# A decoder of twelve phases: ScalarE makes the attention rows, zeros leave from SyncE, and the capacity phase is reordered

## The diff under test

In the attention phases GpSimd works out minus the mean times the reciprocal deviation by two more products, and ScalarE makes the rows xn from it by activations with a scale and a bias; VectorE's rows_out is gone. In the alibi phase the four zero transfers are issued by SyncE. In the capacity phase the initial sums are written group by group within the loop; in the experts' loop ScalarE and PE take the stages of an iteration in the reverse order, the oldest expert first; and the row buffers are eight, so that seven gathers go ahead. The semaphores' counts follow and are left out here.

```diff
@@ -248,6 +249,10 @@
                     nc.gpsimd.tensor_tensor(rstd[:, 0, :], mv[:, :, 1], rstd[:, 3, :], ALU.add).then_inc(s["pow_step"], 1)
                     pool.wait_ge(s["pow_step"], m + 1)
                     nc.gpsimd.tensor_tensor(rstd[:, 1, :], rstd[:, 0, :], rstd[:, 2, :], ALU.pow).then_inc(s["rstd"], 1)
+                    pool.wait_ge(s["rstd"], m + 1)
+                    nc.gpsimd.tensor_tensor(shift[:, 1, :], mv[:, :, 0], rstd[:, 1, :], ALU.mult).then_inc(s["scaled"], 1)
+                    pool.wait_ge(s["scaled"], m + 1)
+                    nc.gpsimd.tensor_tensor(shift[:, 2, :], shift[:, 1, :], shift[:, 0, :], ALU.mult).then_inc(s["shift"], 1)
 
                 def spread_k(m, par, t):
                     if t == 0:
...
@@ -272,6 +277,7 @@
                 nc.gpsimd.memset(rstd[:, 2, :], -0.5).then_inc(s["set"], 1)
                 nc.gpsimd.memset(rstd[:, 3, :], LN_EPS).then_inc(s["set"], 1)
                 nc.gpsimd.memset(pace[:, :], 0.0).then_inc(s["set"], 1)
+                nc.gpsimd.memset(shift[:, 0, :], -1.0).then_inc(s["set"], 1)
                 pool.wait_ge(s["set"], SET)
                 pool.wait_ge(s["loaded"], LOADED)
 
...
@@ -305,6 +311,14 @@
 
             @block.scalar
             def _(act):
+                def rows_out(m, tiles):
+
+                    act.wait_ge(s["shift"], m + 1)
+                    act.wait_ge(s["xT_in"], m)
+                    for t in tiles:
+                        nc.scalar.activation(xn[:, t, :], x[:, bass.ds(m * TPG + t, 1), :].rearrange("p a d -> p (a d)"), ACT.Identity,
+                                             bias=shift[:, 2, t:t + 1], scale=rstd[:, 1, t:t + 1]).then_inc(s["xn"], 1)
+
                 def rows_in(m):
                     act.wait_ge(s["xT_in"], m + 1)
                     nc.scalar.copy(xnT[:, :], side).then_inc(s["xT_out"], 1)
...
@@ -364,10 +378,12 @@
                 def group(g, par):
                     n = TPG * g
                     if first(g):
+                        rows_out(0, range(TPG))
                         if bias == "dist":
                             act.wait_ge(s["bias_step"], 1)
                             nc.scalar.activation(bias_sb, bias_sb, ACT.Ln).then_inc(s["bias_step"], 1)
                         rows_in(0)
+                        rows_out(1, range(TPG))
                         k_in(0, 0)
                         q_in(0, 0)
                         v_in(0, 0)
@@ -386,6 +402,8 @@
                                 k_in(g + 1, 1 - par)
                             elif t == 1:
                                 v_in(g + 1, 1 - par)
+                        if has(g + 2) and t >= 2:
+                            rows_out(g + 2, (2 * t - 4, 2 * t - 3))
 
                 each_pair(act, group, 2)
 
...
@@ -530,13 +548,6 @@
                         last = nc.vector.bn_aggr(mv[:, t, :], stat[:, t, :])
                     last.then_inc(s["stat"], 1)
 
-                def rows_out(m):
-                    dve.wait_ge(s["rstd"], m + 1)
-                    dve.wait_ge(s["xT_in"], m)
-                    for t in range(TPG):
-                        nc.vector.tensor_scalar(xn[:, t, :], x[:, bass.ds(m * TPG + t, 1), :].rearrange("p a d -> p (a d)"),
-                                                mv[:, t, 0:1], rstd[:, 1, t:t + 1], ALU.subtract, ALU.mult).then_inc(s["xn"], 1)
-
                 def softmax(g, n, t):
                     dve.wait_ge(s["scores"], n + 1)
                     if not (isinstance(n, int) and n < TPG):
...
@@ -606,9 +617,7 @@
                     n = TPG * g
                     if first(g):
                         stats(0)
-                        rows_out(0)
                         stats(1)
-                        rows_out(1)
                         prepare_bias()
                         softmax(0, 0, 0)
                         softmax(0, 1, 1)
...
@@ -623,8 +632,6 @@
                             softmax(g + 1, n + t + 2, t - 2)
                         if t == 1 and has(g + 2):
                             stats(g + 2)
-                        if t == 2 and has(g + 2):
-                            rows_out(g + 2)
                         if t == 2 and not first(g):
                             add_out(g - 1)
                     if final(g):
...
@@ -777,6 +784,13 @@
                                  (slope[:, :], dram["L0_attn_alibi_slope"].unsqueeze(1).to_broadcast([P, 1]))):
                     sp.dma_start(dst, src, allow_slow_non_contiguous=True).then_inc(s["loaded"], 16)
 
+                sp.wait_ge(s["loaded"], 16 * 5)
+                sp.wait_ge(core.cleared, 1)
+                whole = core.sorted.rearrange("(p r) d -> p (r d)", p=P).rearrange("p (a n) -> p a n", n=1024)
+                for n in range(4):
+                    part = whole[:, 21 * n:21 * n + 21, :]
+                    sp.dma_start(part, core.zero[:, :].unsqueeze(1).to_broadcast([P, 21, 1024])).then_inc(core.cleared, 16)
+
             @block.gpsimd
             def _(pool):
                 norm.pool_setup(pool)
...
@@ -787,14 +801,6 @@
 
             @block.scalar
             def _(act):
-
-                act.wait_ge(s["loaded"], 16 * 5)
-                act.wait_ge(core.cleared, 1)
-                whole = core.sorted.rearrange("(p r) d -> p (r d)", p=P).rearrange("p (a n) -> p a n", n=1024)
-                for n in range(4):
-                    part = whole[:, 21 * n:21 * n + 21, :]
-                    act.dma_start(part, core.zero[:, :].unsqueeze(1).to_broadcast([P, 21, 1024])).then_inc(core.cleared, 16)
-
                 def projected(m):
                     act.wait_ge(s["y"], m + 1)
 
...
@@ -2606,9 +2612,6 @@
                                      (tri[:, :, :], dram["c_tri8"]), (number[:, :], dram["c_bit"])):
                         sp.dma_start(dst, src).then_inc(s["loaded"], 16)
 
-                    sp.dma_start(sum_d[0][0:N, :].rearrange("(t p) d -> p t d", p=P), x[:, :, :]).then_inc(s["copied"], 16)
-                    clear = sum_d[1][0:N, :].rearrange("(p r) d -> p (r d)", p=P).rearrange("p (a n) -> p a n", n=1024)
-                    sp.dma_start(clear, core.zero[:, :].unsqueeze(1).to_broadcast([P, N * D // P // 1024, 1024])).then_inc(s["copied"], 16)
                     sp.wait_ge(s["zero"], 1)
                     sp.dma_start(rows_d[N:N + CAP, :], spare[:, :]).then_inc(s["copied"], 16)
                     for n in range(2):
@@ -2627,11 +2630,15 @@
                         out = rows_d[bass.ds(g * GT, GT), D:ROW].rearrange("(t p) n -> p t n", p=P)
                         sp.dma_start(out, wts[:, par, :, :]).then_inc(s[f"weighed{par}"], 16)
 
+                        part = [d[bass.ds(g * GT, GT), :] for d in sum_d]
+                        sp.dma_start(part[0].rearrange("(t p) d -> p t d", p=P), x[:, bass.ds(g * TPG, TPG), :]).then_inc(s["copied"], 16)
+                        sp.dma_start(part[1].rearrange("(p r) d -> p (r d)", p=P), core.zero[:, 0:GT]).then_inc(s["copied"], 16)
+
                     each_pair(sp, group)
                     for par in range(2):
                         sp.wait_ge(s[f"stored{par}"], 16 * GROUPS // 2)
                         sp.wait_ge(s[f"weighed{par}"], 16 * GROUPS // 2)
-                    sp.wait_ge(s["copied"], 80)
+                    sp.wait_ge(s["copied"], 16 * (2 * GROUPS + 3))
                     sp.wait_ge(s["loaded"], 64)
 
                 @block.gpsimd
...
@@ -2769,7 +2776,7 @@
 
 
         ROUNDS = CAP // 8
-        DEPTH = 6
+        DEPTH = 8
         with ExitStack() as ctx:
             sb = lambda n, shape, dt=F32: core.sb(ctx, f"L2f_{n}", shape, dt)
             unit = sb("unit", [E, UNITS])
...
@@ -2834,23 +2841,23 @@
                 @block.scalar
                 def _(act):
                     for i in range(E + 2):
-                        if i < E:
-                            act.wait_ge(s["rowT"], i + 1)
-                            if i > 1:
-                                act.wait_ge(s["gu"], i - 1)
-                            nc.scalar.copy(rowT[:, i % 2, :], bank[:, 2, 0:P]).then_inc(s["rowTc"], 1)
+                        e = i - 2
+                        if 0 <= e:
+                            act.wait_ge(s["hT"], e + 1)
+                            if e > 1:
+                                act.wait_ge(s["y"], e - 1)
+                            nc.scalar.copy(hT[:, e % 2, :], bank[0:FF, 4, 0:P]).then_inc(s["hTc"], 1)
                         e = i - 1
                         if 0 <= e < E:
                             act.wait_ge(s["gu"], e + 1)
                             if e > 1:
                                 act.wait_ge(s["h"], e - 1)
                             nc.scalar.activation(gs[:, e % 2, :], bank[:, 3, 0:FF], ACT.Silu).then_inc(s["gs"], 1)
-                        e = i - 2
-                        if 0 <= e:
-                            act.wait_ge(s["hT"], e + 1)
-                            if e > 1:
```

(53 more changed lines are left out.)

## The program it belongs to

```python
x = x + _L0_attn_ref(_layernorm(x), ...)      # alibi phase
x = x + _L0_xattn_ref(_layernorm(x), ctx, ...) # attention phases: L0x, L1a, L1x, L2x, L3x

def _layernorm(x, axis=-1, eps=1e-05):
    m, v = jnp.mean(x, axis=axis, keepdims=True), jnp.var(x, axis=axis, keepdims=True)
    return (x - m) / jnp.sqrt(v + eps)

def attention(x, ctx):                        # 16 heads of 8
    scores = einsum('bhqd,bhkd->bhqk', q, k) * scale + bias   # L3x has no bias
    return einsum('bhqk,bhkd->bhqd', softmax(scores), v) @ Wo + bo

def _L2_ffn_ref(...):                         # capacity phase: 64 experts, 8 a row, 128 places each
    pos = cumsum(one_hot(topk_idx)) - 1       # place of a row in its expert's buffer
    buf = zeros((E, CAP + 1, h)).at[e, pos_c].set(x[token])[:, :CAP]
    y = einsum('eci,eih->ech', silu(buf @ w_gate) * (buf @ w_up), w_down)
    return zeros((n, h)).at[token].add(y_slots * w_slot)
```

## The kernel as it stood

| | value |
|---|---|
| median of 3 runs | 5214.91 us |
| the profiled execution: own time, span | 5210.79 us, 5208.8 us |
| busy over the span | PE 3631.9, DVE 3235.1, ACT 1768.7, POOL 1961.5 us |
| L0x, window 260 to 390 us (130 us) | PE 108.19, DVE 122.83, ACT 77.28, POOL 89.33 us; granted clock 0.92 |
| L3x, window 4420 to 4550 us (130 us) | PE 113.24, DVE 122.00, ACT 82.56, POOL 45.74 us; granted clock 0.97 |
| rows xn, start of the first and of the last | L0x 237.4 and 536.4 us; L3x 4309.1 and 4575.8 us |
| one steady group of L0x (from one maximum to the one four tiles on) | 339.06 to 359.50 us |
| experts, start of the first and of the last product h (64 of them) | 3590.6 and 3828.4 us |
| the four zero transfers | 10752 KB each, median 60.8 us from issue to landing |
| DMA, first and second 130 us | 365 and 33 GB/s |

### One profiled run, no edit

How to read it: one execution, slowest core, us unless ns; L and a number is a source line. 1 busy time by engine, 2 the same in 40 slices (tenths; PEclk the granted TensorE clock), 3 DMA queues, 4 the chain that set the end, 5 groups by cost and what they waited for, 6 DMA issues and landing times. The chain is left out here.

```text
span 5208.8 us, 118348 instructions
## 1 busy us (share of the span) xinstructions
PE 3631.9 (70%) x43656; PEld 2636.0 (51%) x43656; DVE 3235.1 (62%) x8117; ACT 1768.7 (34%) x3595; POOL 1961.5 (38%) x1912
## 2 busy tenths in 40 slices
PE   2687559916878779798988686222437777877986
PEld 1455459814545557566665454111225555655654
DVE  2699643448979964366665798785125547965533
ACT  0255225504545543233333454001111115632321
POOL 0266553555656632110000565003631113334344
PEclk9899669967988988899999798555558888976997
DMA  9100037720010000000000102201230000002662
GB/s 365 32 16 12 17 114 225 241 66 4 0 26 15 12 5 0 23 2 2 2 2 2 35 14 66 83 23 20 43 90 1 0 0 20 16 19 80 193 202 80
DMA packets 228945, 282.22 MB, mean 54 GB/s; under 512 B 44128, under 2 KB 171552, under 8 KB 228448
## 3 DMA queue, kind: packets, MB, share of 16 engines
q1 hardware_dynamic: 188768, 183.56, 12.2%
q0 software_dynamic: 28832, 44.15, 3.5%
q10 hardware_dynamic: 11040, 50.33, 2.5%
HBM read 172.73 MB, written 105.22 MB: 53 GB/s over the span
## 5 line engine op out<-in xcount | busy, mean ns | idle before, releaser
L2458 DVE TENSOR_TENSOR L2a_act<-banks,L2a_sig 128x512 f32<-128x512 f32 x128 | 88.5, 691 | 227.3 <-ACT L2a_sig L2252 227.1
L2188 POOL TENSOR_TENSOR L2a_rt<-L2a_mv,L2a_lift 128x4 f32<-128x4 f32 x16 | 3.2, 199 | 554.8 <-DVE L2a_mv L2445 554.8
L1126 POOL DMA_INDIRECT sorted_rows<-L3f_xn,L3f_there x128 | 124.7, 974 | 153.5 <-DVE L3f_there L1446 109.4
L1126 POOL DMA_INDIRECT sorted_rows<-L0f_xn,L0f_there x128 | 124.8, 975 | 152.5 <-DVE L0f_there L1446 110.3
L2352 PEld LDWEIGHTS banks<-L2a_square,L2a_aT 128*128 128x128 f32 x1024 | 131.6, 194 | 81.5 <-ACT L2a_aT L2256 71.1
L264 POOL TENSOR_TENSOR L1a_sc<-L1a_sc,L1a_mx 128x1024 f32<-128x1024 f32 x64 | 122.2, 1909 | 113.1 <-DVE L1a_mx L560 113.1
L264 POOL TENSOR_TENSOR L1x_sc<-L1x_sc,L1x_mx 128x1024 f32<-128x1024 f32 x64 | 122.2, 1909 | 104.9 <-DVE L1x_mx L560 104.9
L264 POOL TENSOR_TENSOR L0x_sc<-L0x_sc,L0x_mx 128x1024 f32<-128x1024 f32 x64 | 122.2, 1910 | 103.1 <-DVE L0x_mx L560 103.1
L1494 DVE TENSOR_TENSOR L0f_yo<-banks,L0f_wc 128x256 f32<-128x256 f32 x80 | 33.9, 424 | 203.6 <-PE banks L1343 200.3
L264 POOL TENSOR_TENSOR L2x_sc<-L2x_sc,L2x_mx 128x1024 f32<-128x1024 f32 x64 | 122.2, 1910 | 100.2 <-DVE L2x_mx L560 100.2
L1343 PEld LDWEIGHTS banks<-L0f_wc,L0f_h 128*128 128x128 f32 x1280 | 155.3, 192 | 4.1
(11 more groups left out here) (711 smaller groups left out, 11736.0 us busy)
## 6 DMA issues: line engine op xcount, KB each, us to landing
L0f_wc<-in_L_cat SPq DMA_DIRECT2D x80, 578.0 KB
sorted_rows<-zero ACTq DMA_DIRECT2D x4, 10752.0 KB, 60.8
L3f_wc<-in_L3f_cat SPq DMA_DIRECT2D x80, 384.0 KB
L0f_rt<-sorted_rows SPq DMA_DIRECT2D x80, 128.0 KB
sorted_rows<-L0f_yo SPq DMA_DIRECT2D x80, 128.0 KB, 2.8
L3f_rt<-sorted_rows SPq DMA_DIRECT2D x80, 128.0 KB
sorted_rows<-L3f_yo SPq DMA_DIRECT2D x80, 128.0 KB, 2.8
L0x_kv<-in_ctxT SPq DMA_DIRECT2D x16, 256.0 KB
```

The lines of the kernel that those rows point to most:

```text
L1126: nc.gpsimd.indirect_dma_start(rows_d, bass.IndirectOffsetOnAxis(there[:, par, 2 * t + c:2 * t + c + 1], 0), norm.xns[par][:, t, :], None) ...
L2458: V.tensor_tensor(a, b_hid, sig[:, half, :], ALU.mult).then_inc(s["act"], 1)
```

## Expected

In three places another engine was taken to set the pace: ScalarE's queue, VectorE with PE close behind, and waits in the capacity phase. 66 + 150 + 8 - 5 + 17 + 33 = 269 us less gives 4946 us, range 4895 to 5015.

## On the chip

Faster: a run takes 6.6% less time than it did.

The changed kernel takes 4869.99 us (median of 4 runs, 4869.04 to 4880.38) against 5215.39 us: a ratio of 0.9343, 95% interval 0.9328 to 0.9357, or 345 us less. The profiled execution took 4880.38 us, the longest of the four, its span is 4878.6 us.

What follows compares the result with a forecast made beforehand.

Steps and rivals of the forecast that it cites:

- the deduction for a PE "close behind": Four attention phases with a bias: PE, busy 108 of 130 us, lets only 2.5 us return in 15 groups each, 150 us.
- the smaller terms for L3x and for the experts: Attention phase without a bias: rows off VectorE give 8 us; capacity phase: less waiting among the 64 experts gives 33 us.
- The comparison with L3x: Attention phases: L3x runs at about 18 us a group with rows still on VectorE, against 20.4 us in L0x.
- the first of the four passes lies across a GpSimd subtraction: Attention phases with a bias: VectorE's rows cost 3.43 us a group because this pass meets a 1.93 us GpSimd operation.
- The longer chain ahead of the first group: Start of the five attention phases: costs 1 us a phase, 5 us in all.
- The alibi phase: Zero transfers off ScalarE's queue: its first copy starts near 28 us and not at 94.38, about 66 us less.
- The capacity phase: Initial sums written in parts give 17 us, and less waiting among the 64 experts gives 33 us.
- The wait of 18.89 us while routing: Capacity phase: VectorE waits once for a store of rows behind two large copies; writing them in parts leaves 17 us.
- The experts: Capacity phase: 3.78 us each against about 3.2 of GpSimd work; oldest first and seven gathers ahead save 64 x 0.52, 33 us.
- The way to slower: Attention phases: ScalarE's rows and GpSimd's products join the softmax loop, 1.7 us in 80 groups, +136, 5285 us; chance slower 0.02.

## Afterwards

### Why the prediction was right in direction and too small in size

The kernel became 345 us faster; 269 were forecast, and the time of 4870 us lies below the range. The three places were the right ones. One step failed, the deduction for a PE "close behind" in the attention phases, and the smaller terms for L3x and for the experts were sized too small as well.

**The main cause: VectorE's time in the attention phases, which lost 214 of the 345 us.** With the attention part alone the kernel takes 4993 us, 219 less. VectorE was busy 123 of 130 us there and spent 3.43 us of every group of four tiles on the normalised rows. The prediction gave only 2.5 us of them back, since PE, busy 108 of 130, "comes close behind". This is the step that failed: the four phases with a bias gave 199 us and not 146. PE was no limit at that point. Its 108 of 130 us are 17.0 us of a group of 20.4, which is no more than the group took in the end, and part of them ran at the lower clock: in one group it waited 3.66 us for VectorE and then ran 5 us at a mean clock of 0.66. With the rows gone from VectorE its clock is 1.00 throughout and it is busy 117 of 130 us, 15.3 us of a group. In L0x the group goes from 20.4 to 17.0 us, by the whole 3.4. That it is VectorE's time and not the rows' path through ScalarE is shown by the changed kernel with the same four passes put back on VectorE as filler that nobody reads: the four phases are as long as before, within 2.3 us each, and the kernel takes 5091 us.

**In L1a more than the passes came back.** Its group went from about 20.1 to 16.1 us, 4.0 less, of which the passes are 3.43. The rest goes with the clock, by three groups of L1a in the kernel before (windows: start and end, length, then sum of us and instructions of PE, PEld, DVE, ACT and POOL, granted clock, DMA share, GB/s):

```profile
1241.41:1260.82 19.41, 15.66 (x348) 10.99 (x350) 19.10 (x30) 11.93 (x23) 12.80 (x11) 1.00 0.01 3
1280.61:1300.64 20.03, 16.59 (x338) 11.59 (x338) 19.19 (x30) 11.30 (x23) 12.81 (x11) 0.91 0.00 1
1381.31:1402.21 20.90, 17.47 (x338) 12.42 (x338) 19.28 (x30) 11.50 (x23) 12.84 (x11) 0.84 0.00 0
```

At a mean clock of 1.00 the group took 19.41 us, at 0.91 20.03 and at 0.84 20.90, with VectorE busy 19.1 to 19.3 us in each and idle 0.3, 0.8 and 1.6 us; 19.41 less the passes is 16.0, close to the 16.1 to which L1a came. So, as an estimate, 0.6 us in each of 14 groups, 9 of L1a's 57 us, go with the clock; no run changed the clock by itself. In L0x it cost nothing: VectorE waits some 0.5 us a group for PE before and after, and with two maxima as filler the clock stayed at 1.00 and the group still grew by the filler's 1.27 us.

**The comparison with L3x was read too roughly.** The prediction took L3x, the attention phase without a bias, at "about 18 us a group with its rows still on VectorE", as the level to which the others would come. Its usual groups took 17.6 us, rows included at 1.1 us; without the rows it runs at 16.6, and the others came to 17.0 (L1a to 16.1).

**Why the passes were dear.** The prediction said that the first of the four passes lies across a GpSimd subtraction. The row that it read merges the four. One by one, they are these (timeline of the kernel before in narrow windows, then GpSimd beside them):

```profile
349.31 0.34 DVE L537 TENSOR_SCALAR L0x_xn<-x_resident,L0x_mv,L0x_rstd 128x128 f32 x1
349.56 1.93 DVE L537 TENSOR_SCALAR L0x_xn<-x_resident,L0x_mv,L0x_rstd 128x128 f32 x1
351.41 1.08 DVE L537 TENSOR_SCALAR L0x_xn<-x_resident,L0x_mv,L0x_rstd 128x128 f32 x1
352.41 0.33 DVE L537 TENSOR_SCALAR L0x_xn<-x_resident,L0x_mv,L0x_rstd 128x128 f32 x1
```

```profile
349.47 1.93 POOL L264 TENSOR_TENSOR L0x_sc<-L0x_sc,L0x_mx 128x1024 f32<-128x1024 f32 x1 [0.71 <-DVE L0x_mx L560]
351.37 1.03 POOL L258 TENSOR_TENSOR L0x_kbd<-L0x_kT,L0x_mask 128x512 f32<-128x512 f32 x1
```

It is the second pass that is held up, by the subtraction that began 0.09 us ahead of it, and then the third, by GpSimd's next product, which began 0.04 us ahead; each ends 0.08 to 0.09 us behind the GpSimd operation. The first is over after 0.34 us. So it is in each of the 14 looped groups of the four phases with a bias. The subtraction costs 1.6 us and the product 0.7, so of the 3.43 us about 1.1 is work and 2.3 waiting. With a filler of two maxima in the same place, which take 0.68 us each beside GpSimd too, the group of L0x grew by 1.25 us and not by 3.4, and the kernel by 85 us. By the Trainium skill, "SBUF — State Buffer", section "SBUF: two separate sides", VectorE and GpSimd share one pair of ports as an exclusive lock that whichever starts first holds for its whole instruction, and that a VectorE operation needs in a two-port mode but not with one input in the plain mode; the trace agrees, with 1.93 and 1.08 us for passes that start behind a GpSimd operation, 0.34 for the one that starts ahead of it, and 0.674 to 0.677 for a maximum. The same skill, "Perfetto Trace Analysis", section "Optimizing Scalar/DVE Operations", advises to move work to ScalarE where VectorE is saturated, and warns that GpSimd may not help; here ScalarE needs 0.49 us a pass for VectorE's 0.34, and the kernel gains 219 us by it.

**L3x** gave 14.6 us and not 7. The passes took 1.1 us in its 14 looped groups, 15 us. The deduction was again for a PE that was taken to be close. Part of its gain may be the clock: three of its groups took 19.1 us and not 17.6 before, and none does after.

**The longer chain ahead of the first group**, taken at 1 us a phase, is small as forecast: VectorE's first maximum comes 0.3 to 2.9 us later in four of the five phases and 1.1 earlier in L2x.

**The alibi phase** was right: 66 us forecast, 66.4 measured in the trace. ScalarE's queue was blocked for 69.63 us by the issue of four transfers, and SyncE, which has nothing else to do, is blocked as long. The transfers do not end long before the phase does, as was said, but in time: near 133 us, with the phase's end at 160.

**The capacity phase** gave 63 us and not 50. The wait of 18.89 us while routing went in full (17 forecast). The experts gave 45, from the first to the last scatter, and not 33: the prediction divided the whole stretch by 64 (3.78 us an expert), took a new pace of 3.2 for all of it, and kept 0.52 of the 0.58 us between. But the last experts have no gather and follow in 2 us. The steady pace before was 3.89 us between scatters, after it is 3.19; 57 intervals at 0.70 give 40 us, and two more gathers sent ahead turn three intervals of 3.89 into short ones, 5 us more. The prediction named both the order and the gathers as the cure. Either alone suffices: the order alone saves 46 us, the eight buffers alone 43, and with both the experts lose no more.

**The way to slower** (ScalarE's in-order rows join the softmax loop) did not come up: ScalarE waits for GpSimd's products nowhere in a steady group, and is busy 102 of 130 us.

**The range** ended 51 us below the forecast. The four phases with a bias alone gave 53 us more than was forecast for them, and L3x and the capacity phase 21 more.

### What to carry to other kernels

Where one engine is busy 95% and another waits for it once in a group, take the first one's whole removed time as the gain, as it came back here, unless the second one's busy time in a group is above what would be left; and remember that such a busy time is longer where a part of it ran at the lower clock. A merged row of a timeline can hide which of its instructions was held up: look at them one by one before naming the cause. For a loop with a prologue and an epilogue, take the pace from neighbouring starts in its middle and not from its length divided by its rounds. When two remedies serve the same wait, expect one gain and not two.

### What the runs showed of the hardware

- A VectorE pass over 128x128 float32 from SBUF to SBUF takes 0.33 to 0.34 us alone. One that started 0.09 us behind a GpSimd operation of 1.93 us took 1.93, and one that started 0.04 us behind a GpSimd operation of 1.03 us took 1.08; GpSimd's subtraction is hardly longer for it (1.93 against 1.90). A maximum over 128x512 from SBUF is not touched (0.674 to 0.677 us).
- Four transfers of 10752 KB each keep the queue that issues them for 70 us, ScalarE's (69.63) as much as SyncE's (70.22). Behind them on ScalarE its first copy came at 94.38 us; with them on SyncE it came at 28.20.
- The clock of TensorE was at its lower level, 1.2 GHz, for 3.4 us in a group of L0x, 0.75 us after a wait of 3.66 us had ended, and at 2.4 GHz in the groups without the wait. In a group of L1a with a wait of 3.31 us it stayed at 2.4 GHz. The lower clock cost L0x nothing, since VectorE set the pace: its group lost just the 3.4 us of the passes. In L1a of the kernel before a group took 19.41 us at a mean of 1.00, 20.03 at 0.91 and 20.90 at 0.84.
